# Moving four small steps of a batch pipeline between VectorE, ScalarE and GpSimd

## The chip, the cores and the metric

The kernel runs on one core of a Trainium2 chip. A core has five engines that run their own instruction queues and wait for each other only through semaphores: TensorE (PE in the profile), VectorE (DVE), ScalarE (ACT), GpSimd (POOL) and SyncE (SP), which only starts transfers here. The metric is the time of one execution on the device, in microseconds; less is better.

## What is computed

One transformer block over 32 sequences of 256 tokens with 128 features, in fp32. A layer norm with modulation and a gated linear attention come first, then a second layer norm with modulation (result `h`), and on `h` a feed-forward part with its own attention and a mixture of four experts. The change touches only the attention and the routing of that second part:

```
a = rmsnorm(h, norm1_w)
q = rope(a @ Wq.T);  latent = layernorm(a @ Wdkv.T);  k = rope(latent @ Wuk.T);  v = latent @ Wuv.T
p = softmax(causal(q @ k.T) / sqrt(8))                     # 16 heads of 8
r = h + (p @ v) @ Wo.T
m = rmsnorm(r, norm2_w);  expert = argmax(m @ gate_w.T + gate_b)
out = x + gb * (r + expert's two layers on m)
```

## The kernel before

The first part (`linear_attention`) runs over 16 pairs of sequences up to about 450 us. Then `feed_forward` runs over the 32 batches in turns, in a software pipeline of eight stages: in turn i, batch i+4 is in the stage NORM, i+3 in PROJ, i+2 in STACK, i+1 in MAXI, i in PROB, i-1 in LATE, i-2 in TAIL and i-3 in ROUTE. Turns -4 to 33 are run, turns 6 to 26 in a loop. Each engine has a `body` that goes through eight slots (j = 0 to 7) and issues, in the order written there, what falls into each slot for each stage; no scheduler reorders it. So the order on an engine is that of its `body`, and an instruction that waits holds up all behind it on its engine. After the turns come the tiles of the experts (up to about 1320 us) and the output.

Tokens lie on the 128 partitions, so a batch is two tiles of 128 rows. What matters of a turn:

- NORM (L1349 to L1353, L1405 to L1409): layer norm and modulation to `h`, kept in `r_res`; ScalarE squares and sums its rows, GpSimd makes `s1r` (one over the root mean square), DVE scales the rows by it in slot 7 into `a1` (L1407), and PE transposes `a1` in the next turn's slot 0.
- PROJ and STACK: PE projects the queries (slot 2) and keys (slot 6), with heads down the partitions and 256 tokens along the row, once plain and once with the halves swapped. `rotate` on DVE multiplies these by cosine and sine into `rt1` and `rt2` (L1266, L1267), `rotated` on GpSimd adds them into `rt` (L1045). The sum is then split into three bf16 parts: ScalarE rounds it (`part`, L1129), DVE takes the rest (`rest_of`, L1273), ScalarE rounds that (L1129), DVE takes the last (`last_part`, L1333), and SyncE stores each part (`part_store`, L937). For the keys this falls into slots 0 to 2 of the turn after (stage STACK), for the queries into slots 4 to 6.
- MAXI: PE makes the scores in twelve groups of 512 columns into two banks of PSUM in turn (`scores_for_max`, L1564 to L1576), DVE reduces each to its rows' negated maxima in `nm` (`maximum`, L1249). The table `MAXIMA` says which groups fall into which slot; the first of a slot goes ahead of the slot's other chains on PE, the others behind. A group waits until the one two before it is reduced.
- PROB, slots 0 and 1: `largest_in_parts` on DVE splits the 32 maxima of a row into three bf16 parts (L1279 to L1285: cast, remainder, cast, remainder), PE transposes them (L1631), ScalarE copies them out (L1163), SyncE stores them (L952) and loads them as further rows of the queries (L960). In SyncE's list that load stands behind the stores of the keys' parts.
- PROB from slot 4 and LATE up to slot 3: PE makes the scores again, now with the maxima subtracted (`scores_for_exp`, L1528 and L1532), ScalarE takes the exponential (L1117), GpSimd sets the keys behind the query to zero (`keys_after_queries`, L1037, called a mask below), and PE multiplies by the values (L1551).
- TAIL: the attention's output is added to `r_res` (L1400); in slot 5 DVE copies the tokens' numbers beside the rows (L1374) and scales the rows by `s2r` (L1376).
- ROUTE, slot 6: GpSimd writes the rows with two indirect stores (L1084) to their expert's region.

## Time and profile before

| | us |
|---|---|
| median of 3 runs (lowest, highest) | 1386.12 (1385.27, 1390.16) |
| the profiled execution | 1385.11 |
| its span, first to last instruction | 1383.3 |
| DVE busy over the span | 1035.6 (75%) |
| PE busy over the span | 1080.0 (78%) |
| ScalarE, GpSimd busy | 624.7, 625.0 (45% each) |

The share of busy time is a mean over stages, so it is read stage by stage and turn by turn. In the views below a row of the timeline gives the start and the length of an instruction and, in brackets, how long its engine had been idle and who ended that. "issue" is time in which the engine waited for nothing that the profile shows. PEld is PE's load of weights. A time after "<-" in a row of groups is idle time, by who ended it.

### The profile page before, as it was taken

The page shows a single profiled execution, that of the slowest core. Times are in us where ns is not written, and L with a number is a line of the kernel's source. Part 1 is how long each engine was busy: PE and PEld are TensorE (multiplying, and loading weights), DVE is VectorE, ACT ScalarE, POOL GpSimd, SP SyncE. Part 2 cuts the span into 40 slices and gives each one's busy share as a digit, 9 for nine tenths or more (in the row PEclk, how much of TensorE's full clock was granted, in tenths as well). Part 3 has the DMA queues.
Part 4 walks back from the last instruction along what each step waited for, and adds up shares of the span by engine and source line. Part 5 has one row for each costly group of instructions (what it writes and reads, how often), then busy time and mean ns, then how long its engine had stood idle before and what let it go on. Part 6 is the DMA issues. An engine that isn't in the chain of part 4 may idle for free.

```text
span 1383.3 us, 34129 instructions
## 1 busy us (share of the span) xinstructions
PE 1080.0 (78%) x9664; PEld 769.9 (56%) x9664; DVE 1035.6 (75%) x2752; ACT 624.7 (45%) x1489; POOL 625.0 (45%) x896
## 2 busy tenths in 40 slices
PE   3768888888884379888888888888888873999950
PEld 1456455554643246656555565655565652999950
DVE  2858787787874379988988988988989853555547
ACT  2423544545441126555555555555555551444420
POOL 0522222122223436666666666666666543344420
PEclk9979999999996579999999999999999985999985
DMA  7100000000000354334334434434434400121138
GB/s 216 34 5 5 8 4 8 4 8 4 8 4 4 67 113 103 89 88 103 93 88 101 95 85 100 92 87 98 97 92 90 89 12 27 53 59 57 55 97 236
DMA packets 112770, 92.43 MB, mean 67 GB/s; under 512 B 12739, under 2 KB 104547, under 8 KB 109318
## 3 DMA queue, kind: packets, MB, share of 16 engines
q1 hardware_dynamic: 108358, 82.75, 25.4%
q0 software_dynamic: 4352, 8.96, 2.0%
q8 instruction: 28, 0.46, 0.1%
q14 instruction: 32, 0.26, 0.1%
HBM read 51.44 MB, written 39.44 MB: 66 GB/s over the span
## 4 chain that ended last, share of the span: by engine, by line
PE 23%; DVE 20%; issue 12%; ACT 4%; DMA 3%; POOL 3%; DVEq 1%; ACTq 0%; SPq 0%; POOLq 0%
PE PS L1739 5%; PE PS L1726 5%; DVE nm L1249 4%; DVE a L1407 2%; PE PS L1551 2%; ACT pexp L1117 2%; PE PS L1668 2%; DVE rt L1267 1%; PE PS L1576 1%; DMA o_sb<-y_dram 1%; PE PS L1736 1%; PE PS L1515 1%; PE PS L1571 1%; PE PS L1669 1%; DVE xn L1353 1%
## 5 line engine op out<-in xcount | busy, mean ns | idle before, releaser
L1249 DVE TENSOR_REDUCE nm<-PS 128x2 f32<-128x512 f32 (+1 forms) x384 | 255.0, 683 | 37.4 <-PE PS L1576 27.1
L1117 ACT ACTIVATE pexp<-PS 128x512 f32<-128x512 f32 x384 | 215.1, 596 | 141.3 <-PE PS L1528 95.1
L1037 POOL TENSOR_SCALAR_AFFINE_SELECT pexp<-pexp 128x512 f32<-128x512 f32 x256 | 167.4, 654 | 158.7 <-ACT pexp L1117 158.1
L1551 PE MATMUL PS<-pexp,v 128*32 128x256 f32 (+1 forms) x2048 | 111.1, 335 | 1.0 <-ACT o_sb L1123 0.6
L1100 POOL DMA_INDIRECT y_dram<-rt,to x68 | 65.3, 961 | 102.1 <-ACT rt L1208 81.8
L1576 PE MATMUL PS<-ks,qs 128*128 128x256 bf16 x512 | 97.7, 273 | 0.0
L1571 PE MATMUL PS<-above_sb,ident_b 128*128 128x256 bf16 x256 | 71.4, 279 | 27.0 <-DVE nm L1249 22.7
L564 PE MATMUL PS<-qg_bd,kg 128*128 128x512 f32 x128 | 59.4, 607 | 26.9 <-DVE sg L429 25.1
L1528 PE MATMUL PS<-qs,ks 128*128 128x256 bf16 x512 | 79.9, 277 | 0.2 <-DMA qs<-negmax_dram 0.2
L221 POOL TENSOR_SCALAR ln_ve<-ln_mv 128x4 f32<-128x4 f32 x16 | 3.7, 230 | 168.8 <-DVE ln_mv L367 168.8
L1551 PEld LDWEIGHTS PS<-pexp,v 128*32 128x32 f32 x2048 | 54.0, 110 | 45.5 <-issue 20.2
L1739 PE MATMUL PS<-pexp 128*128 128x128 f32 x544 | 76.9, 285 | 0.0
L1726 PE MATMUL PS<-o_sb,pexp 128*128 128x128 f32 x544 | 75.3, 281 | 0.0
L1084 POOL DMA_INDIRECT rows_dram<-a,row_at x64 | 64.7, 1011 | 20.3 <-issue 16.8
L237 POOL TENSOR_TENSOR x_res<-x_res,yg 128x512 f32 (+1 forms) x16 | 20.3, 1268 | 108.7 <-DVE yg L403 108.7
L1515 PE MATMUL PS<-ident_sb,a 128*128 128x128 f32 x128 | 28.4, 305 | 52.5 <-DVE a L1407 41.2
L1213 ACT ACTIVATE pexp<-PS 128x512 f32<-128x512 f32 x68 | 40.6, 598 | 59.8 <-PE PS L1739 34.8
L1739 PEld LDWEIGHTS PS<-pexp 128*128 128x128 f32 x544 | 67.5, 195 | 0.0
L550 PE MATMUL PS<-wvg,hT 128*128 128x512 f32 x128 | 59.1, 604 | 9.7 <-DVE og L472 9.7
L1726 PEld LDWEIGHTS PS<-o_sb,pexp 128*128 128x128 f32 x544 | 66.2, 192 | 0.5
L1469 DVE COPY pexp<-w 128x512 f32 x68 | 29.2, 430 | 46.9 <-PE PS L1739 25.5
L319 ACT ACTIVATE sq<-PS 128x1024 f32<-128x1024 f32 x16 | 16.4, 1025 | 104.5 <-PE PS L593 104.5
(236 smaller groups left out, 2937.4 us busy)
## 6 DMA issues: line engine op xcount, KB each, us to landing
parts_dram<-parts SPq DMA_DIRECT2D x64, 192.0 KB, 2.1
qs<-parts_dram SPq DMA_DIRECT2D x32, 384.0 KB
ks<-parts_dram SPq DMA_DIRECT2D x32, 384.0 KB
parts_dram<-parts SPq DMA_DIRECT2D x64, 128.0 KB, 1.8
pexp<-rows_dram SPq DMA_DIRECT2D x68, 64.5 KB, 1.8
mod_bc<-rowmod_dram SPq DMA_DIRECT2D x32, 128.0 KB, 3.0
parts_dram<-parts SPq DMA_DIRECT2D x64, 64.0 KB, 1.5
o_sb<-y_dram SPq DMA_DIRECT2D x16, 256.0 KB, 4.1
```

Of the source, the lines that this page charges most:

```text
L564: pe.matmul(PS[:, 4 + j, :], kg[:, j * P:(j + 1) * P], qg_bd[:, j, :, :].rearrange("p h t -> p (h t)"), start=True, stop=True).then_inc(S[ ...
L1037: pool.affine_select(out=buf, in_=buf, compare_op=ALU.is_ge, fill=0.0, base=0, pattern=[[0, 4], [1, P]], channel_multiplier=-1).then_inc(S ...
L1084: pool.indirect_dma_start(rows_dram[:, :], bass.IndirectOffsetOnAxis(row_at[:, t:t + 1], 0), a2[s.par][:, t, :], None).then_inc(rows_out, 16)
L1100: pool.indirect_dma_start(y_dram[:, :], bass.IndirectOffsetOnAxis(to[n.c % 4][:, 0:1], 0), ys[n.c % 4][:, :], None).then_inc(y_out[n.c % 4 ...
L1117: act.activation(pexp[:, hg % 2, x * 512:(x + 1) * 512], PS[:, PB[g % 2], :], ACT.Exp, scale=float(MD) ** -0.5).then_inc(S["prob_ready"], 1)
L1249: dve.tensor_reduce(to, PS[:, XB[g % 2], :].rearrange("p (h k) -> p h k", h=heads), AX.X, ALU.max, negate=True)\
L1528: mm = pe.matmul(bank[:, c * T:(c + 1) * T], k[:, 4 * hg + 2 * x + c, 0:P], q[:, 4 * hg + 2 * x + c, :], start=True, stop=True)
L1551: mm = pe.matmul(PS[32 * c:32 * c + 32, OB, o], v1[s.par][:, kt, rd, e, c, :], pexp[:, hg % 2, pr], start=(kt == 0 and e == 0), stop=(kt = ...
L1571: pe.matmul(bank.rearrange("p (h k) -> p h k", h=2)[:, :, P:2 * P], ident_b[:, :], above[:, :].unsqueeze(1).broadcast_to([P, 2, P]), start ...
L1576: mm = pe.matmul(bank[:, c * T:(c + 1) * T], q[:, h, P:2 * P], k[:, h, :], start=False, stop=True, skip_group_check=True)
L1726: mm = pe.matmul(bank, hidT[n.par][:, m, :], w2_now[n.par][:, m, :], start=False, stop=(m == HT - 1))
L1739: mm = pe.matmul(PS[:, HB[n.par], m * P:(m + 1) * P], w1_now[n.par][:, m * P:(m + 1) * P], xsT[n.par][:, :], start=False, stop=True, skip_ ...
```

## The change

Six edits, all in `feed_forward`:

1. The row scaling of `a1` goes from DVE to ScalarE, the engine that squares these rows, in the same slot 7, as two copies with a scale.
2. The tokens' numbers (`a2`'s last column) are written by GpSimd in slot 6, as a product with ones, and no longer by DVE in slot 5.
3. `largest_in_parts` goes from DVE (slot 0 of stage PROB) to GpSimd (slot 7 of stage MAXI, so at the end of the turn before). The casts become products with a broadcast one.
4. `nm` has three buffers in place of one, and `maximum` waits for the remainder (`n_r1`) of three batches before.
5. A rotation is one product of 512 elements over the joined cosine and sine (`rope`) in place of two of 256.
6. `MAXIMA` is spread anew: two groups in slot 0, and one in slot 3.

```diff
-    MAXIMA = ((0,), (1,), (2, 3), (4, 5), (6, 7), (8, 9), (10, 11), ())
+    MAXIMA = ((0, 1), (2,), (3, 4), (5,), (6, 7), (8, 9), (10, 11), ())
...
-        rt1 = sb("rt1", [P, 2, T])
-        rt2 = sb("rt2", [P, 2, T])
+        rt12 = sb("rt12", [P, 2, 2, T])
+        rt1, rt2 = rt12[:, :, 0, :], rt12[:, :, 1, :]
...
-        nm = sb("nm", [P, TB, MH])
+        nm = [sb(f"nm{n}", [P, TB, MH]) for n in range(3)]
...
+            def largest_in_parts(s):
+
+                wait(pool, "max_ready", s)
+                wait(pool, "nTp", s + -1)
+                apart(pool)
+                one_each = keep1[:, 0:1].unsqueeze(1).broadcast_to([P, TB, MH])
+                pool.tensor_tensor(nparts[:, :, 0, :], nm[s.par][:, :, :], one_each, ALU.mult).then_inc(S["n_0"], 1)
+                wait(pool, "n_0", s)
+                pool.tensor_tensor(nr[:, :, :], nm[s.par][:, :, :], nparts[:, :, 0, :], ALU.subtract).then_inc(S["n_r1"], 1)
+                wait(pool, "n_r1", s)
+                pool.tensor_tensor(nparts[:, :, 1, :], nr[:, :, :], one_each, ALU.mult).then_inc(S["n_1"], 1)
+                wait(pool, "n_1", s)
+                pool.tensor_tensor(nparts[:, :, 2, :], nr[:, :, :], nparts[:, :, 1, :], ALU.subtract)\
+                    .then_inc(S["n_ready"], 1)
...
+                    if j == 6 and on_(TAIL):
+                        s = i + TAIL
+                        if not isinstance(s.n, int) or s.n > 2:
+                            pool.wait_ge(rows_out, 16 * TB * (s.n + -2))
+                        apart(pool)
+                        pool.tensor_tensor(a2[s.par][:, :, D], token[:, bass.ts(s.n, TB)], keep1[:, 0:TB], ALU.mult).then_inc(S["number_ready"], 1)
...
+                    if j == 7 and on_(MAXI):
+                        largest_in_parts(i + MAXI)
...
+                    if j == 7 and on_(NORM):
+                        s = i + NORM
+                        wait(act, "f_rstd2", s)
+                        wait(act, "a1Tp", s + -1)
+                        apart(act)
+                        for t in range(TB):
+                            act.activation(a1[:, t, :], r_res[:, bass.ts(s.n, TB), :][:, t, :],
+                                           ACT.Copy, scale=s1r[:, t:t + 1]).then_inc(S["a1_ready"], 1)
...
-                wait(dve, "n_ready", s + -1)
+                wait(dve, "n_r1", s + -3)
...
-                dve.tensor_tensor(rt1[:, x, :], PS[:, WB, 0:T], rope_cos[:, :], ALU.mult).then_inc(S["rt1_ready"], 1)
-                dve.tensor_tensor(rt2[:, x, :], PS[:, WB, T:2 * T], rope_sin[:, :], ALU.mult).then_inc(S["rt2_ready"], 1)
+                dve.tensor_tensor(rt12[:, x, :, :], PS[:, WB, :].rearrange("p (c t) -> p c t", c=2), rope[:, :, :], ALU.mult)\
+                   .then_inc(S["rt2_ready"], 1)
...
-                    if j == 0 and on_(PROB):
-                        largest_in_parts(i + PROB)
...
-                        dve.tensor_copy(a2[s.par][:, :, D], token[:, bass.ts(s.n, TB)]).then_inc(S["number_ready"], 1)
...
-                    if j == 7 and on_(NORM):
-                        s = i + NORM
-                        wait(dve, "f_rstd2", s)
-                        wait(dve, "a1Tp", s + -1)
-                        for t in range(TB):
-                            dve.tensor_scalar(a1[:, t, :], r_tile(s, t), s1r[:, t:t + 1], None, ALU.mult)\
-                               .then_inc(S["a1_ready"], 1)
```

How the rows stand then. First GpSimd from slot 6 of a turn to slot 1 of the next, before. AFFINE_SELECT is a mask, the DMA row the indirect stores, `rt` the sum of the rotated keys; the number of a line is that of the program the rows are from.

```order
L1037 AFFINE_SELECT pexp<-pexp 128x4x128
L1084 DMA rows_dram<-a_0,row_at 33792x129 x2
L891 REGISTER_ALU
L1037 AFFINE_SELECT pexp<-pexp 128x512
L1045 TENSOR_TENSOR rt<-rt 128x256
L891 REGISTER_ALU
L1037 AFFINE_SELECT pexp<-pexp 128x4x128
```

And the same place now.

```order
L1036 AFFINE_SELECT pexp<-pexp 128x4x128
...
L1090 TENSOR_TENSOR a_1<-token,keep 128x2
L1105 DMA rows_dram<-a_0,row_at 33792x129 x2
L890 REGISTER_ALU
L1036 AFFINE_SELECT pexp<-pexp 128x512
...
L1045 TENSOR_TENSOR nparts<-nm,keep 128x2x16
L1047 TENSOR_TENSOR nr<-nm,nparts 128x32
L1049 TENSOR_TENSOR nparts<-nr,keep 128x2x16
L1051 TENSOR_TENSOR nparts<-nr,nparts 128x2x16
L1058 TENSOR_TENSOR rt<-rt 128x256
```

The tokens' numbers stand ahead of the indirect stores, and the four operations on the maxima between the second mask and `rt`.

Next DVE around the boundary of two turns (slot 7, then slot 0), before: the rotation of the keys, the attention's output `on`, the row scaling, the maxima's parts, the first maximum, and `rest_of`.

```order
L1266 TENSOR_TENSOR rt<-PS,rope_cos_sb 128x256
L1267 TENSOR_TENSOR rt<-PS,rope_sin_sb 128x256
L1257 RECIPROCAL rec<-PS 128x32
L1260 TENSOR_TENSOR on<-PS,rec 128x256
L1407 REGISTER_ALU
L1407 TENSOR_SCALAR a<-r_res,s1r 128x128
...
L1279 CAST nparts<-nm 128x2x16
L1281 TENSOR_TENSOR nr<-nm,nparts 128x32
L1283 CAST nparts<-nr 128x2x16
L1285 TENSOR_TENSOR nparts<-nr,nparts 128x2x16
L891 ISA
L1249 TENSOR_REDUCE nm<-PS 128x4
L1273 TENSOR_TENSOR rr<-rt,parts 128x256
```

And now.

```order
L1295 TENSOR_TENSOR rt<-PS,rope_sb 128x512
L890 REGISTER_ALU
L1286 RECIPROCAL rec<-PS 128x32
L1289 TENSOR_TENSOR on<-PS,rec 128x256
L890 ISA
L1278 TENSOR_REDUCE nm<-PS 128x4
L890 REGISTER_ALU
L1278 TENSOR_REDUCE nm<-PS 128x4
L1302 TENSOR_TENSOR rr<-rt,parts 128x256
```

Six operations are gone between `on` and `rest_of`, and a second maximum stands there, which came after `rest_of` before.

## Rows read from the trace of the kernel before

In rows 1 and 2 the columns are the stretch, its length, then for PE, PEld, DVE, ACT and POOL the busy time with the number of instructions, PE's granted clock as a share, the share of the DMA engines, and GB/s.

**Rows 1.** Busy time by engine in the stage of the batches: columns below

```profile
450.00:1160.00 710.00, 579.71 (x5824) 398.17 (x5824) 590.64 (x1728) 376.00 (x1056) 434.98 (x702) 0.95 0.38 87
```

**Rows 2.** The same view for one settled turn

```profile
778.80:799.20 20.40, 17.45 (x185) 12.05 (x183) 18.41 (x54) 11.67 (x33) 13.68 (x23) 1.00 0.44 94
```

**Rows 3.** Timeline of GpSimd: start us, us, engine, line, operation, what ended idle time

```profile
778.40 0.64 POOL L1037 TENSOR_SCALAR_AFFINE_SELECT pexp<-pexp 128x512 f32<-128x512 f32 x1 [0.29 <-ACT pexp L1117]
779.22 1.06 POOL L1084 DMA_INDIRECT rows_dram<-a,row_at  x1 [0.18 <-issue]
...
781.55 0.65 POOL L1037 TENSOR_SCALAR_AFFINE_SELECT pexp<-pexp 128x512 f32<-128x512 f32 x1
782.15 0.75 POOL L1045 TENSOR_TENSOR rt<-rt 128x256 f32<-128x256 f32 x1
...
787.82 0.69 POOL L1037 TENSOR_SCALAR_AFFINE_SELECT pexp<-pexp 128x512 f32<-128x512 f32 x1 [0.43 <-ACT pexp L1117]
...
794.15 0.69 POOL L1030 TENSOR_TENSOR s2r<-s2e,mhalf 128x2 f32<-128x2 f32 x1 [0.15 <-POOL s2e L1027]
794.81 0.73 POOL L1045 TENSOR_TENSOR rt<-rt 128x256 f32<-128x256 f32 x1
...
798.81 0.64 POOL L1037 TENSOR_SCALAR_AFFINE_SELECT pexp<-pexp 128x512 f32<-128x512 f32 x1 [0.30 <-ACT pexp L1117]
```

**Rows 4.** Timeline of PE and ScalarE in the second half of the turn

```profile
791.32 0.61 PE L1528 MATMUL PS<-qs,ks 128*128 128x256 bf16 x4
...
795.66 0.42 ACT L1129 ACTIVATE parts<-rt 128x256 bf16<-128x256 f32 x1 [2.16 <-POOL rt L1045]
...
797.56 1.09 ACT L1117 ACTIVATE pexp<-PS 128x512 f32<-128x512 f32 x2
```

**Rows 5.** Waits, 600 to 1000 us: total us, times, longest us

```profile
PEld PS L1528 <- DMA qs<-negmax_dram: 0.6, 3, 0.2
```

**Rows 6.** Timeline of DVE and SyncE around the keys' last part

```profile
785.02 0.41 DVE L1273 TENSOR_TENSOR rr<-rt,parts 128x256 f32<-128x256 f32 x1
...
787.59 0.42 DVE L1333 TENSOR_TENSOR parts<-rr,parts 128x256 bf16<-128x256 f32 x1
...
788.75 0.29 SPq L960 DMA_DIRECT2D qs<-negmax_dram  x1
```

**Rows 7.** Groups on DVE, 600 to 1000 us: busy us, mean ns, idle before

```profile
L1249 DVE TENSOR_REDUCE nm<-PS 128x2 f32<-128x512 f32 (+1 forms) x236 | 156.5, 682 | 19.1 <-PE PS L1576 15.7 <-PE PS L1568 0.4 <-issue 0.3
L1407 DVE TENSOR_SCALAR a<-r_res,s1r 128x128 f32 (+1 forms) x38 | 24.9, 695 | 0.0
...
L1266 DVE TENSOR_TENSOR rt<-PS,rope_cos_sb 128x256 f32<-128x256 f32 x39 | 16.3, 417 | 0.0
...
L1374 DVE COPY a<-token 128x2 f32 (+1 forms) x20 | 11.1, 554 | 7.4 <-POOL s2r L1030 7.3 <-issue 0.2
L1279 DVE CAST nparts<-nm 128x32 bf16<-128x32 f32 x19 | 10.6, 560 | 0.0
...
L1285 DVE TENSOR_TENSOR nparts<-nr,nparts 128x32 bf16<-128x32 f32 x19 | 3.6, 192 | 0.7
```

**Rows 8.** Groups on GpSimd by shape, whole program, same columns

```profile
L1045 POOL TENSOR_TENSOR rt<-rt 128x256 f32<-128x256 f32 x64 | 47.2, 738 | 12.2 <-DVE rt L1267 12.1
...
L237 POOL TENSOR_TENSOR x_res<-x_res,yg 128x512 f32 x12 | 15.2, 1268 | 59.4 <-DVE yg L403 59.4
...
L1027 POOL TENSOR_SCALAR s1e<-s 128x2 f32<-128x2 f32 x32 | 6.2, 194 | 3.6 <-ACT sqj L1135 1.0
```

**Rows 9.** Timeline of two stretches in which DVE meets GpSimd's masks

```profile
1090.14 0.64 POOL L1037 TENSOR_SCALAR_AFFINE_SELECT pexp<-pexp 128x512 f32<-128x512 f32 x1 [0.77 <-ACT pexp L1117]
...
1090.50 0.55 DVE L1273 TENSOR_TENSOR rr<-rt,parts 128x256 f32<-128x256 f32 x1
...
1121.88 1.80 POOL L1037 TENSOR_SCALAR_AFFINE_SELECT pexp<-pexp 128x512 f32<-128x512 f32 x3
1121.94 1.80 DVE L1285 TENSOR_TENSOR nparts<-nr,nparts 128x32 bf16<-128x32 f32 x1
```

More of the change, by code:

```diff
@@ L653, in sb @@
         return ctx.enter_context(nc.sbuf_tensor(name, shape, dt))
-    rope_cos = sb("rope_cos_sb", [P, T])
-    rope_sin = sb("rope_sin_sb", [P, T])
+    rope = sb("rope_sb", [P, 2, T])
     above_f = sb("above_f", [P, P])
@@ L688, in feed_forward_constants @@
     b20 = sb("b20", [P, NE * (HID + D) // P])
-    LOADS = [(rope_cos, "rope_cos"), (rope_sin, "rope_sin"), (above_f, "above"), (wq2, "wq2"), (wuk2[0:LAT, :], "wuk2"),
+    LOADS = [(rope[:, 0, :], "rope_cos"), (rope[:, 1, :], "rope_sin"), (above_f, "above"), (wq2, "wq2"), (wuk2[0:LAT, :], "wuk2"),
              (cum_keep, "first_of_four"), (wdkv, "wdkv"), (wuv[0:LAT, :], "wuv"), (wo2, "wo2"), (n1w, "n1w"), (n2w, "n2w"),
@@ L703, in feed_forward_constants @@
     fills += [(wuk2[LAT:P, :], 0.0), (wuv[LAT:P, :], 0.0)]
-    return {"rope_cos": rope_cos, "rope_sin": rope_sin, "above_f": above_f, "above": above, "ident_b": ident_b, "cum_keep": cum_keep,
+    return {"rope": rope, "above_f": above_f, "above": above, "ident_b": ident_b, "cum_keep": cum_keep,
             "wq2": wq2, "wuk2": wuk2, "wdkv": wdkv, "wuv": wuv, "wo2": wo2, "n1w": n1w,
@@ L709, in feed_forward_constants @@
             "keep1": keep1, "rows_of": rows_of, "b20": b20,
-            "names": ("rope_cos", "rope_sin", "above_f", "above", "ident_b", "cum_keep", "wq2", "wuk2",
+            "names": ("rope", "above_f", "above", "ident_b", "cum_keep", "wq2", "wuk2",
                       "wdkv", "wuv", "wo2", "n1w", "n2w", "lng", "lnb", "gw",
@@ L751, in feed_forward @@
         r_res = sb("r_res", [P, B * TB, D])
-        (rope_cos, rope_sin, above_f, above, ident_b, cum_keep, wq2, wuk2,
+        (rope, above_f, above, ident_b, cum_keep, wq2, wuk2,
          wdkv, wuv, wo2, n1w, n2w, lng, lnb, gw,
@@ L872, in feed_forward @@
                "la_ready": TB, "max_mm": 12, "max_ready": 12, "prob_mm": 12, "prob_ready": 12, "diag_ready": 8,
-               "pv_done": 4, "o_ready": 2, "v_ready": 2, "rt1_ready": 2, "rt2_ready": 2,
+               "pv_done": 4, "o_ready": 2, "v_ready": 2, "rt2_ready": 2,
                "rt_ready": 2, "p0_ready": 2, "rr1_ready": 2, "p1_ready": 2, "parts_ready": 2, "t_sq": TB, "a2_ready": TB,
@@ L876, in feed_forward @@
         NAMES = ("f_stats f_mean f_eps f_rstd f_xn f_scaled h_ready2 f_sq f_eps2 f_rstd2 a1_ready a1Tp a1T_ready lat_mm "
-                 "la_stats la_mean la_eps la_rstd la_ready laTp laT_ready q_mm k_mm rt1_ready rt2_ready rt_ready p0_ready rr1_ready "
+                 "la_stats la_mean la_eps la_rstd la_ready laTp laT_ready q_mm k_mm rt2_ready rt_ready p0_ready rr1_ready "
                  "p1_ready parts_ready v_mm v_ready max_mm max_ready n_0 n_r1 n_1 n_ready nTp nT_ready prob_mm prob_ready "
@@ L1038, in keys_after_queries @@
                                    pattern=[[0, 4], [1, P]], channel_multiplier=-1).then_inc(S["diag_ready"], 1)
+            def largest_in_parts(s):
[11 more added lines that the diff above has]
+                    .then_inc(S["n_ready"], 1)
             def rotated(s, x):
-                wait(pool, "rt1_ready", s, x + 1)
                 wait(pool, "rt2_ready", s, x + 1)
@@ L1245, in maximum @@
             def maximum(s, g):
[L1246 removed]
+                wait(dve, "n_r1", s + -3)
                 wait(dve, "max_mm", s, g + 1)
[L1248 removed]
+                to, heads = (nm[s.par][:, 0, 4 * g:4 * g + 4], 4) if g < 4 else (nm[s.par][:, 1, 2 * g - 8:2 * g - 6], 2)
                 dve.tensor_reduce(to, PS[:, XB[g % 2], :].rearrange("p (h k) -> p h k", h=heads), AX.X, ALU.max, negate=True)\
@@ L1273, in rest_of @@
                 dve.tensor_tensor(rr[:, x, :], rt[:, x, :], parts[:, 0, x, :], ALU.subtract).then_inc(S["rr1_ready"], 1)
-            def largest_in_parts(s):
-                wait(dve, "max_ready", s)
-                wait(dve, "nTp", s + -1)
-                dve.tensor_copy(nparts[:, :, 0, :], nm[:, :, :]).then_inc(S["n_0"], 1)
-                wait(dve, "n_0", s)
-                dve.tensor_tensor(nr[:, :, :], nm[:, :, :], nparts[:, :, 0, :], ALU.subtract).then_inc(S["n_r1"], 1)
-                wait(dve, "n_r1", s)
-                dve.tensor_copy(nparts[:, :, 1, :], nr[:, :, :]).then_inc(S["n_1"], 1)
-                wait(dve, "n_1", s)
-                dve.tensor_tensor(nparts[:, :, 2, :], nr[:, :, :], nparts[:, :, 1, :], ALU.subtract)\
-                   .then_inc(S["n_ready"], 1)
             def choose(s):
```

1 line of the change is left out of this document (removed).

## The prediction

> **What bounds the kernel now.** I began with the stages. The turns over the 32 batches run from about 450 to 1160 us, half of the span, and the change touches only them. There DVE and PE are each busy for over four fifths [rows 1]. In one settled turn DVE is busy 18.41 of 20.40 us and PE 17.45 [rows 2], so the share alone names neither: if DVE's work vanished, PE would still need 17.5.
>
> Next the waits and the order of time. All times below are those of the turn that runs on GpSimd from 778.40 to 798.81, 20.41 us. In its first half, DVE goes through its list with hardly a gap, and the others wait for it. In its second half there is a chain over three engines. PE's scores for the exponentials start at 791.32. ScalarE makes the exponentials. GpSimd masks them, makes `s2r` at 794.15 and adds the rotated queries at 794.81. ScalarE, idle for 2.16 us until then, rounds them at 795.66, and by 797.56 it reaches the exponentials that GpSimd masks at 798.81 [rows 3, 4]. Those pieces follow each other without slack: from 791.32 to 798.81 is 7.49 us, and whatever delays 791.32 delays the next turn.
>
> What releases 791.32? Mostly PE's own queue. But the scores also need the negated maxima that SyncE fetches at 788.75 (L960), and in 3 of the some 20 turns between 600 and 1000 us they already waited for that transfer, 0.2 us at most [rows 4, 5]. So the transfer lands about 0.2 us before it is needed (estimate; bounds 0 and 0.4). L960 stands in SyncE's queue behind the store of the keys' last part, which waits for `last_part` on DVE at 787.59 [rows 6].
>
> **The change part by part.**
>
> *DVE gives up work.* Per turn: two row scalings of 0.695 us, the token copy 0.554, the first cast 0.560, and a remainder, cast and remainder of about 0.19 each (the rest of L1279 to L1285) [rows 7]. That is 1.39 + 0.55 + 0.56 + 0.57 = 3.07 us. The rotation's two products of 0.417 become one of 512 elements, which is about a maximum over 512 elements (0.682) [rows 7]: 0.15 less than the two together, and less than that where they overlap; twice a turn. I cost this relief at little, because of what comes next.
>
> *The row scaling on ScalarE.* Two copies with a scale, 128x128 each, cost about 0.3 each, an estimate from the 0.42 of one of 256 columns [rows 4]. They stand in slot 7 behind its exponentials, in a stretch where ScalarE waits for PE's next scores. Hidden. PE's transposes of `a1` come about 0.7 us earlier; the maxima g0 and g1, which the new table puts there in a row, use that up. The transposes of the maxima (L1631) on PE end up where they were, since g2 must wait for the reduction of g0.
>
> *The token number on GpSimd.* One 128x2 product, about 0.2 us, as the small operation of that size (0.194) [rows 8], with 0.7 as the far end if it cost what the power does, between the mask at 778.40 and the two indirect stores.
>
> *The maxima's parts on GpSimd.* Four dependent operations of 32 elements. The rows give 0.738 us at 256 elements and 1.268 at 512, so 2.07 ns an element and 0.21 us fixed: 0.27 each [rows 8]. Each waits for the one before, 0.15 us as `s2r` for `s2e` [rows 3]. So 4 x 0.27 + 3 x 0.15 = 1.53. Below, 0.194 each would make it 1.2; above, the power takes 0.69 for two columns [rows 3], but it is another function; I take 0.4 each as the end, which makes 2.0.
>
> Where do they stand? Between the mask at 781.55 and the sum of the rotated keys (`rt`) at 782.15, in a stretch where GpSimd has no gap worth the name from 778.40 on (the second indirect store is like the first) [rows 3]. So `rt` starts 0.20 + 1.53 = 1.73 us later. Cover: after `rt` ScalarE needs 0.85 until it rounds (794.81 to 795.66), 0.42 to round, and 0.1 to hand over (estimate), so `rest_of` could start at 782.15 + 1.37 = 783.52. DVE came only at 785.02. The slack is 1.50. It is used up: `rest_of` starts at 785.25. DVE is early by then, thanks to the relief, and waits. Up to `last_part` the same operations follow as before, 787.59 - 785.02 = 2.57 [rows 6], so `last_part` would start at 787.82.
>
> *The collision.* At 787.82 GpSimd starts the next mask [rows 3]. Its time hangs on PE and ScalarE, and by the above they keep theirs. An operation of DVE with two inputs in SBUF does not run beside such a mask: at 1090.50 `rest_of` met one that had begun at 1090.14, and took 0.55 us in place of 0.41, ending 0.27 after it. At 1121.94 a remainder of 0.19 took 1.80 beside three masks in a row [rows 9]. So if `last_part` comes between 787.82 and 788.47, it ends at 788.47 + 0.27 = 788.74, against 788.00 before. L960 and its landing follow by 0.74. Less the slack of 0.2, the scores start 0.54 us late, and so does the next turn. This is a plateau: whatever GpSimd's new work costs from 1.73 up to 2.4 us, the price is the same.
>
> When DVE is the first, the row is milder. The mask at 787.82 overlaps `last_part`, which was running, and takes 0.69 against 0.64, 0.05 more [rows 3, 6]. The Trainium skill, SBUF — State Buffer, section "SBUF: two separate sides", has the first comer keep the shared port pair for its whole instruction. By that rule the mask at 787.82 would have ended at 788.00 + 0.64 = 788.64 and not 788.51, 0.13 us later; if the end of the mask set the turn, that would be 27 x 0.13 = 3.5 us in the case without collision. The trace does not bear that half of the rule out, the other half it does.
>
> *The token number off DVE.* The scalings of `a2` move up to where the copy stood. The copy takes 0.554 for two columns because the `rt` of 794.81 runs beside it [rows 3, 7]. Now the scaling meets that `rt`, and ends as before. No gain.
>
> *How many turns.* GpSimd has the indirect stores from turn 3, and keys to rotate up to turn 29: 27 turns. 27 x 0.54 = 14.6. In the others GpSimd has room; I cost them at nothing. The profiled execution took 1385.11 us with its span of 1383.3; with the sum 1399.7. The median of the runs is 1.0 above: **1401 us**.
>
> **The rivals.**
>
> *A: `last_part` slips in ahead of the mask.* GpSimd's work costs 1.2 to 1.7 instead of 1.73, which 0.05 less for an operation would do. Then the turn moves by last_part's own shift, from -0.3 to +0.2 less slack: -0.25 to +0.05 us, 27 times, 1379 to 1388, likeliest 1385. For it: the margin in my sum is nil, and each of its terms is good to 0.05. Against it: four operations with a strided or broadcast operand and a 16-bit output are more likely above the line than below. 0.24.
>
> *B: faster, DVE was the bound.* If GpSimd's additions find room (because its front half moves earlier with ScalarE), what is next is PE: its queue could start the scores at 790.9 to 790.7 in place of 791.32, since DVE reaches everything earlier. 27 x 0.4 to 0.6 = 11 to 16 us: 1370 to 1375. It decides once the new GpSimd work stays under 1.3 us in effect. For it: DVE's 18.41 of 20.40, and 3 us leave it. Against it: GpSimd has no gap between 778.40 and 783.5. 0.20. A full microsecond a turn (1358) I give no share of its own.
>
> *C: two masks in a row.* If GpSimd is late enough that the masks close up, a DVE operation waits for both, as the 1.80 us row shows: 0.65 more a turn, 27 x 1.2 = 32: 1418. It needs GpSimd 0.6 later than I have it. 0.08.
>
> **How the numbers follow.** Forecast 0.48, its own range 1395 to 1406 (0.34 to 0.74 a turn, for a slack of 0.4 to 0). To hold 8 in 10 the range leaves out C and about half of B: 1372 to 1408. What a measurement of this kernel can tell from no change is 0.5%, 6.9 us: 1379.2 to 1393.0. Faster: B 0.20 and a little of A 0.02. Same: the rest of A, 0.22, and the forecast's low edge, 0.03. Slower: 0.45 of the forecast and C, 0.53.
>
> **What would show it.** The turn in the new profile: 20.9 to 21.0 us for the forecast, 20.1 to 20.5 for A, under 20.05 for B. DVE's busy time falls to some 15.5 a turn in all cases. The four new GpSimd operations at 0.27 with gaps of 0.15. DVE idle before `rest_of` of the keys, released by ScalarE, about 0.8. `last_part` of the keys at 0.8 to 0.9 us instead of 0.41. PE's scores waiting for the transfer of the maxima in most turns. The forecast is wrong if `last_part` keeps its 0.41, or if the scores' start is again set by PE's queue.

## The result, and the profile after

The changed kernel took **1374.24 us** in the median of 6 runs (1373.22 to 1379.75), beside 1386.25 (1385.27 to 1390.56) of the kernel before. The ratio is **0.991, 95% interval 0.989 to 0.994**: 12 us faster, where 1401 us and slower was forecast. The profiled execution took 1373.22 us, its span 1371.0.

Busy time in the whole stage, to be read beside [rows 1], and in two turns, beside [rows 2]; columns as there:

```profile
450.00:1160.00 710.00, 573.52 (x5825) 400.30 (x5825) 527.91 (x1461) 394.29 (x1121) 472.19 (x867) 0.95 0.39 88
```

```profile
768.50:788.30 19.80, 17.34 (x184) 12.12 (x182) 16.36 (x45) 12.27 (x36) 14.54 (x28) 1.00 0.41 96
788.30:808.80 20.50, 16.78 (x181) 11.85 (x179) 16.25 (x45) 11.62 (x34) 14.32 (x27) 1.00 0.38 87
```

VectorE is relieved (18.41 us in a turn became 16.4) and GpSimd took it up (13.68 became 14.5). That is less relief than forecast (some 15.5 us): in part because the two scalings of `a2`, which now meet GpSimd's sum, take 0.49 us each in the mean, where they took 0.28 before. The two turns differ by 0.7 us, which before they did not.

The chain that ended last, shares by engine, of the page before and of the page after:

```profile
PE 23%; DVE 20%; issue 12%; ACT 4%; DMA 3%; POOL 3%; DVEq 1%; ACTq 0%; SPq 0%; POOLq 0%
```

```profile
PE 18%; issue 14%; POOL 12%; DVE 8%; DMA 7%; ACT 6%; SPq 1%; POOLq 1%; ACTq 1%; DVEq 0%
```

The critical work moved from VectorE to GpSimd and the transfers. One settled turn after, from the mask at 768.26 on, shows the ring that the forecast named (timeline; `negmax` and `nparts` are the maxima and their parts):

```profile
768.26 0.64 POOL L1036 TENSOR_SCALAR_AFFINE_SELECT pexp<-pexp 128x512 f32<-128x512 f32 x1 [0.27 <-ACT pexp L1138]
...
768.86 0.20 POOL L1090 TENSOR_TENSOR a<-token,keep 128x2 f32<-128x2 f32 x1
...
769.35 1.06 POOL L1105 DMA_INDIRECT rows_dram<-a,row_at  x1 [0.29 <-issue]
...
772.29 0.25 POOL L1045 TENSOR_TENSOR nparts<-nm,keep 128x32 bf16<-128x32 f32 x1
...
772.62 0.24 POOL L1047 TENSOR_TENSOR nr<-nm,nparts 128x32 f32<-128x32 f32 x1
...
773.26 0.25 POOL L1051 TENSOR_TENSOR nparts<-nr,nparts 128x32 bf16<-128x32 f32 x1
773.46 0.72 POOL L1058 TENSOR_TENSOR rt<-rt 128x256 f32<-128x256 f32 x1
...
774.67 0.43 DVE L1302 TENSOR_TENSOR rr<-rt,parts 128x256 f32<-128x256 f32 x1 [0.27 <-ACT parts L1150]
...
777.26 0.43 DVE L1349 TENSOR_TENSOR parts<-rr,parts 128x256 bf16<-128x256 f32 x1
...
777.62 0.64 POOL L1036 TENSOR_SCALAR_AFFINE_SELECT pexp<-pexp 128x512 f32<-128x512 f32 x1 [0.47 <-ACT pexp L1138]
...
778.42 0.29 SPq L959 DMA_DIRECT2D qs<-negmax_dram  x1
...
780.64 0.61 PE L1534 MATMUL PS<-qs,ks 128*128 128x256 bf16 x4
```

Measured from the turn's first mask, before [rows 3, 4, 6] and after:

| from the mask, us | before | forecast | after |
|---|---|---|---|
| `rt` of the keys starts | 3.75 | 5.48 | 5.20 |
| `rest_of` (rr) starts | 6.62 | 6.85 | 6.41 |
| `last_part` starts | 9.19 | 9.42 | 9.00 |
| GpSimd's next mask starts | 9.42 | 9.42 | 9.36 |
| SyncE's load of the maxima | 10.35 | 11.09 | 10.16 |
| scores for the exponentials | 12.92 | 13.46 | 12.38 |

`last_part` is 0.36 us **ahead** of the mask and keeps its 0.43 us; it was forecast to meet it. Waits, 600 to 1000 us, beside [rows 5]:

```profile
DVE rr L1302 <- ACT parts L1150: 8.9, 20, 0.8
...
PE PS L1534 <- DMA qs<-negmax_dram: 7.3, 15, 0.8
```

VectorE now waits for the rounded keys in each of the 20 turns, TensorE for the maxima's landing in 15. In the last of each three turns of the loop the ring is longer. The same stretch there:

```profile
793.71 0.72 POOL L1058 TENSOR_TENSOR rt<-rt 128x256 f32<-128x256 f32 x1 [0.37 <-issue]
...
795.10 0.42 DVE L1302 TENSOR_TENSOR rr<-rt,parts 128x256 f32<-128x256 f32 x1 [0.80 <-ACT parts L1150]
...
797.53 0.64 POOL L1036 TENSOR_SCALAR_AFFINE_SELECT pexp<-pexp 128x512 f32<-128x512 f32 x1
797.59 0.60 DVE L1342 CAST row_at<-rowf 128x2 uint32<-128x2 f32 x1
798.10 0.41 DVE L1349 TENSOR_TENSOR parts<-rr,parts 128x256 bf16<-128x256 f32 x1
```

GpSimd's `rt` starts 0.37 us late for no reason but "issue" (the turn is the end of the loop's body), and the cast of `row_at`, 0.17 us elsewhere, stands behind a mask and takes 0.60. In the kernel before, `rt` has no such gap. That is the collision, on the operation ahead of the one that the forecast had, and in one turn of three. In one more turn, at the loop's start, `last_part` itself stood behind a mask:

```profile
614.46 0.64 POOL L1036 TENSOR_SCALAR_AFFINE_SELECT pexp<-pexp 128x512 f32<-128x512 f32 x1 [0.45 <-ACT pexp L1138]
```

```profile
614.59 0.78 DVE L1349 TENSOR_TENSOR parts<-rr,parts 128x256 bf16<-128x256 f32 x1 [0.31 <-issue]
```

It ended at 615.37, 0.27 us after the mask, which is the price that the forecast had named. A simple sign of the collision is the mean time of the cast, between 600 and 1000 us, before and after:

```profile
L1326 DVE CAST row_at<-rowf 128x2 uint32<-128x2 f32 x20 | 3.4, 169 | 2.5
```

```profile
L1342 DVE CAST row_at<-rowf 128x2 uint32<-128x2 f32 x19 | 5.8, 303 | 2.4
```

**Where the 12 us come from.** The starts of SyncE's loads of the maxima (L960 before, L959 after), one a turn, cut the span. The lead-in is the time from the first scaling of weights by VectorE (442.52 before, 442.04 after) to the first of these loads (508.51, 501.25). Loads 7 to 28 are 21 settled turns: 625.00 to 1054.01 before, 616.13 to 1041.80 after.

| stretch | before | after | gain |
|---|---|---|---|
| first part of the program | 442.5 | 442.0 | 0.5 |
| lead-in | 66.0 | 59.2 | 6.8 |
| loads 1 to 7 | 116.5 | 114.9 | 1.6 |
| loads 7 to 28, a turn | 20.43 | 20.27 | 3.3 in all |
| loads 28 to 32, last rows stored | 108.4 | 106.7 | 1.6 |
| tiles of the experts, to the last `y` | 172.5 | 175.1 | -2.6 |
| to the end | 48.4 | 47.4 | 1.0 |

More than half lies in turns that the forecast cost at nothing. The rows there, first VectorE and SyncE before:

```profile
458.63 0.48 DVE L1407 TENSOR_SCALAR a<-r_res,s1r 128x128 f32<-128x128 f32 x2 [6.94 <-POOL s1r L1030]
459.03 0.17 DVE L1412 CAST b_parts<-b 128x20 bf16<-128x20 f32 x1
```

```profile
460.07 0.38 SPq L927 DMA_DIRECT2D bias_dram<-b_parts  x1
...
463.02 0.37 SPq L944 DMA_DIRECT2D mod_bc<-rowmod_dram  x1
```

then the same after:

```profile
451.13 0.17 DVE L1418 CAST b_parts<-b 128x20 bf16<-128x20 f32 x1
...
452.18 0.38 SPq L926 DMA_DIRECT2D bias_dram<-b_parts  x1
...
456.32 0.37 SPq L943 DMA_DIRECT2D mod_bc<-rowmod_dram  x1
...
458.41 0.69 ACT L1214 ACTIVATE a<-r_res,s1r 128x128 f32<-128x128 f32 x2 [1.30 <-POOL s1r L1029]
```

Before, the row scaling waited 6.94 us at the head of VectorE's queue. Behind it stood the split of the biases, which SyncE's queue waits for, and behind that in SyncE's queue the next batch's modulation rows (`mod_bc`). With the scaling on ScalarE, nothing stands behind it there that anyone needs, and `mod_bc` comes 6.7 us sooner.

### The profile page after: what moved, and what is told of

It reads as the page before. It is cut to its first block, busy times and chain, and to the rows that moved or that the text cites. A ratio compares the mean times of both kernels' runs of the same rounds, so it can differ in the third digit from the quotient of the medians.

```text
span 1371.0 us, 34018 instructions
## 1 busy us (share of the span) xinstructions
PE 1076.1 (78%) x9664; PEld 770.8 (56%) x9664; DVE 969.5 (71%) x2464; ACT 642.8 (47%) x1553; POOL 658.1 (48%) x1056
## 4 chain that ended last, share of the span: by engine, by line
PE 18%; issue 14%; POOL 12%; DVE 8%; DMA 7%; ACT 6%; SPq 1%; POOLq 1%; ACTq 1%; DVEq 0%
PE PS L1745 5%; PE PS L1732 5%; ACT pexp L1138 4%; DMA qs<-negmax_dram 3%; POOL rt L1058 3%; POOL rows_dram L1105 2%; POOL pexp L1036 2%; PE PS L1742 1%; DVE nm L1278 1%; ACT parts L1150 1%; PE PS L1534 1%; DMA rt<-rowmod_dram 1%; DMA o_sb<-y_dram 1%; PE PS L1557 1%; PE PS L1521 1%
## 5 line engine op out<-in xcount | busy, mean ns | idle before, releaser
L1036 POOL TENSOR_SCALAR_AFFINE_SELECT pexp<-pexp 128x512 f32<-128x512 f32 x256 | 164.0, 641 | 111.3 <-ACT pexp L1138 110.4
L1534 PE MATMUL PS<-qs,ks 128*128 128x256 bf16 x512 | 83.0, 278 | 12.3 <-DMA qs<-negmax_dram 11.0
L564 PE MATMUL PS<-qg_bd,kg 128*128 128x512 f32 x128 | 59.1, 604 | 26.9 <-DVE sg L429 25.1
L1150 ACT ACTIVATE parts<-rt 128x256 bf16<-128x256 f32 x64 | 26.7, 416 | 97.6 <-POOL rt L1058 97.5
L550 PE MATMUL PS<-wvg,hT 128*128 128x512 f32 x128 | 60.8, 619 | 9.7 <-DVE og L472 9.7
L1475 DVE COPY pexp<-w 128x512 f32 x68 | 32.7, 481 | 49.8 <-PE PS L1745 34.2
L319 ACT ACTIVATE sq<-PS 128x1024 f32<-128x1024 f32 x16 | 16.4, 1025 | 103.9 <-PE PS L593 103.9
```

The costliest lines, as they stand in the source:

```text
L550: pe.matmul(PS[:, 4 + j, :], hT[:, j * P:(j + 1) * P], wvg[:, :], start=True, stop=True)\
L1036: pool.affine_select(out=buf, in_=buf, compare_op=ALU.is_ge, fill=0.0, base=0, pattern=[[0, 4], [1, P]], channel_multiplier=-1).then_inc(S ...
L1534: mm = pe.matmul(bank[:, c * T:(c + 1) * T], k[:, 4 * hg + 2 * x + c, 0:P], q[:, 4 * hg + 2 * x + c, :], start=True, stop=True)
```

## The experiments

**Theory R**: the loop turn is the ring GpSimd, ScalarE, `rest_of`, `last_part`, SyncE's load, scores; what GpSimd is given costs time, the new table gives some back, and the rest of the gain is the place of the row scaling in VectorE's queue. **Rival D**: VectorE was the bound, and its relief is the gain. Each was run in five rounds beside the kernel before; ratios are to that one. Its medians were 1388.53 us beside the first four kernels, 1386.82 beside the next four and 1385.03 beside the last four. "Loop" is loads 7 to 28 by 21, and "lead-in" is as above; both are read from one profiled execution of each kernel.

| kernel | median us | ratio, 95% interval | lead-in | loop |
|---|---|---|---|---|
| the change | 1374.24 | 0.991 (0.989 to 0.994) | 59.2 | 20.27 |
| parts_on_dve | 1374.18 | 0.990 (0.988 to 0.992) | 60.6 | 20.36 |
| scaling_on_dve | 1383.67 | 0.997 (0.996 to 0.999) | 67.9 | 20.30 |
| number_on_dve | 1365.28 | 0.984 (0.982 to 0.986) | 58.9 | 19.94 |
| old_table | 1382.58 | 0.996 (0.994 to 0.998) | 59.2 | 20.45 |
| parts_behind_rt | 1367.81 | 0.987 (0.984 to 0.989) | 60.2 | 19.94 |
| load_ahead | 1363.29 | 0.984 (0.982 to 0.987) | 59.3 | 19.86 |
| two_more_operations | 1380.47 | 0.996 (0.994 to 0.997) | 59.1 | 20.53 |
| three_mends | 1350.41 | 0.974 (0.972 to 0.976) | 60.7 | 19.21 |
| before_scaling_on_scalar | 1378.79 | 0.995 (0.993 to 0.997) | 60.2 | 20.36 |
| before_biases_ahead | 1382.21 | 0.998 (0.996 to 0.999) | 60.8 | 20.43 |
| before_load_ahead | 1387.70 | 1.002 (1.000 to 1.003) | 67.0 | 20.44 |
| mends_parts_on_dve | 1371.87 | 0.990 (0.987 to 0.992) | 60.3 | 20.03 |

The lead-in of the kernel before, 66.0 us, comes again as 67.0 and 67.9 in the two others that have its order there, and as 58.9 to 60.8 in all the rest, so it repeats within some 2 us.

### One part undone at a time

**parts_on_dve**: the maxima's parts back on VectorE, in slot 0 as before.

```diff
-                pool.tensor_tensor(nparts[:, :, 0, :], nm[s.par][:, :, :], one_each, ALU.mult).then_inc(S["n_0"], 1)
...
-                    if j == 7 and on_(MAXI):
-                        largest_in_parts(i + MAXI)
...
+                dve.tensor_copy(nparts[:, :, 0, :], nm[s.par][:, :, :]).then_inc(S["n_0"], 1)
...
+                    if j == 0 and on_(PROB):
+                        largest_in_parts(i + PROB)
```

> The changed kernel with one part undone: the maxima's parts are again four operations of DVE at the head of slot 0 (on the new buffers of nm), everything else as changed. In the changed kernel the settled turn is a ring over GpSimd (mask, number, indirect stores, mask, four operations on the maxima, rt), ScalarE, DVE's rest_of and last_part, SyncE, the landing of the maxima and PE's scores; two turns of three take some 19.9 to 20.1 us, the third 20.8. THEORY R (the ring binds): rt starts 1.17 us earlier, DVE's idle time before rest_of goes, the parts fill the 1.39 us in which DVE waits for PE's first scores, so settled turns become 0.1 to 0.4 shorter and the time is 1366 to 1374. THEORY D (DVE's relief is what paid): DVE has 1.1 us more in each of 32 turns, time 1380 to 1390.

Measured: no difference from the change, 1374.18 us. That is R's upper end, but R missed in the turn, which was to be 0.1 to 0.4 us shorter and is 0.09 longer, though `rt` starts as early as before. D missed too. So in this kernel neither engine is the cheap place for them. On VectorE the groups of lines from 600 to 1000 us are

```profile
L1293 DVE TENSOR_TENSOR nr<-nm,nparts 128x32 f32<-128x32 f32 x20 | 12.5, 624 | 0.7
L1295 DVE CAST nparts<-nr 128x32 bf16<-128x32 f32 x20 | 11.0, 552 | 0.7
L1291 DVE CAST nparts<-nm 128x32 bf16<-128x32 f32 x20 | 8.9, 446 | 1.2 <-issue 1.2
L1297 DVE TENSOR_TENSOR nparts<-nr,nparts 128x32 bf16<-128x32 f32 x20 | 6.4, 319 | 0.7
```

so 1.94 us a turn, since they now run beside GpSimd's masks and sum.

**scaling_on_dve**: the row scaling of `a1` back in VectorE's slot 7.

```diff
-                            act.activation(a1[:, t, :], r_res[:, bass.ts(s.n, TB), :][:, t, :],
-                                           ACT.Copy, scale=s1r[:, t:t + 1]).then_inc(S["a1_ready"], 1)
...
+                            dve.tensor_scalar(a1[:, t, :], r_tile(s, t), s1r[:, t:t + 1], None, ALU.mult)\
+                               .then_inc(S["a1_ready"], 1)
```

> The changed kernel with the row scaling of a1 back on DVE in slot 7. THEORY R: DVE has 1.25 us more between `on` and the first maximum, where it now idles 1.39 us for PE, but PE gets a1 later and starts the first scores some 0.5 us later; the ring does not pass there. 1373 to 1379, with any loss in the turns in which the pipeline fills. THEORY D: 1.25 us more a turn, 1384 to 1392.

Measured: 1383.67 us, which is nearer to D than to R, but not for D's reason. The loop is as it was (20.30 beside 20.27), and the lead-in is back at 67.9. Both ranges missed; R had the wrong size, since it had not yet counted the lead-in. The loop is no measure of VectorE's work alone: it has more to do here, but no mask meets the cast of `row_at` (171 ns in the mean, against 303).

**number_on_dve**: the token number back on VectorE.

```diff
-                        pool.tensor_tensor(a2[s.par][:, :, D], token[:, bass.ts(s.n, TB)], keep1[:, 0:TB], ALU.mult).then_inc(S["number_ready"], 1)
...
+                        dve.tensor_copy(a2[s.par][:, :, D], token[:, bass.ts(s.n, TB)]).then_inc(S["number_ready"], 1)
```

> The changed kernel with the tokens' numbers written by DVE in slot 5 again. THEORY R: the ring loses the operation and its issue, 0.2 to 0.35 us a turn, and DVE's copy hides in the time that the scaling of a2 waits for GpSimd's rt: 27 turns, 1365 to 1371. THEORY D: DVE has 0.2 to 0.5 more a turn, 1376 to 1388.

Measured: 1365.28 us, 9 less, and 0.33 us a turn. In the rows above GpSimd's first store starts 0.45 us after the mask has ended (768.90 to 769.35); in [rows 3] it was 0.18 (779.04 to 779.22). So the 0.20 us product takes 0.27 us of GpSimd's time, and all of it goes into the ring. The turn gains a little more than that because the collision goes as well: the cast of `row_at` takes 169 ns in the mean again, and the last of three turns falls most, from 20.76 to 20.27 us.

**old_table**: the maxima in the old slots.

```diff
-    MAXIMA = ((0, 1), (2,), (3, 4), (5,), (6, 7), (8, 9), (10, 11), ())
+    MAXIMA = ((0,), (1,), (2, 3), (4, 5), (6, 7), (8, 9), (10, 11), ())
```

> The changed kernel with the old spread of the maxima over the slots. THEORY R: the number of operations between rest_of and last_part stays the same, so the ring stays; 1372 to 1378. THEORY D (the second maximum in slot 0 fills DVE's idle time and is what makes the relief count): 1379 to 1388.

Measured: 1382.58 us and 20.45 us a turn, D's range and R's miss. The table alone is worth 0.18 us a turn, which is the whole gain of the loop. Its waits:

```profile
PE PS L1577 <- DVE nm L1278: 25.9, 39, 1.0
...
DVE rr L1302 <- ACT parts L1150: 19.5, 19, 1.3
```

VectorE waits for the late rotated keys for 1.0 us a turn (0.45 with the new table), and TensorE twice a turn for a maximum (11.7 us, 19 times with the new table). The new table lets a maximum run while `rt` is late. But there is a second difference, and it is the forecast's collision:

```profile
L1342 DVE CAST row_at<-rowf 128x2 uint32<-128x2 f32 x19 | 10.4, 548 | 2.4
```

With the old table a mask catches the cast in 18 of 19 turns, with the new one in 6. `last_part` then starts 8.35 us after the turn's first indirect store (771.41 to 779.76), where it is 7.91 in the changed kernel (769.35 to 777.26). Either way D's reading, relief of VectorE, is not what the rows show: one is a fill for a wait that the change itself makes, the other a mask that falls later against VectorE's list. How the 0.18 us divides between the two was not tested.

### The ring shortened and lengthened

**parts_behind_rt**: GpSimd makes the maxima's parts after the sum of the keys and not ahead of it.

```diff
                         rotated(i + STACK, 1)
+                    if j == 0 and on_(PROB):
+                        largest_in_parts(i + PROB)
...
-                    if j == 7 and on_(MAXI):
-                        largest_in_parts(i + MAXI)
```

> The changed kernel with the four operations on the maxima moved on GpSimd from in front of the rotated keys' sum rt to just behind it (start of slot 0). THEORY R (the settled turn is a ring through GpSimd's rt, ScalarE, rest_of, last_part, SyncE, the landing of the maxima and PE's scores): rt starts 1.17 us earlier, DVE no longer waits 0.3 to 0.8 us for it, a turn gets 0.2 to 0.5 shorter: 1360 to 1369. THEORY D (only DVE's or PE's amount of work counts): 1372 to 1377.

Measured: 1367.81 us, 19.94 a turn. VectorE's wait for the keys is gone from the waits, and the third turn is no longer slow (20.02, 19.85 and 19.94 by place in the loop, against 20.08, 19.97 and 20.76).

**load_ahead**: SyncE fetches the maxima ahead of the store of the keys' last part.

```diff
                     part_store(i + STACK, 1, 1)
-                    part_store(i + STACK, 1, 2)
...
                                  maxima.rearrange("o a h t -> (o a) (h t)")).then_inc(negmax_in, 16)
+                if on_(STACK):
+                    part_store(i + STACK, 1, 2)
```

> The changed kernel with SyncE's load of the maxima issued before, not behind, the store of the keys' last part. THEORY R: the load no longer waits for last_part; it lands some 1 us earlier, PE's scores are set by PE's own queue, 0.2 to 0.5 a turn: 1360 to 1369, and PE no longer waits for the landing. THEORY D: 1372 to 1377.

Measured: 1363.29 us, 19.86 a turn. TensorE never waits for the landing, and its product with `wuv`, which had waited 3.6 us for the rotation's product on VectorE, now waits more:

```profile
PE PS L1661 <- DVE rt L1296: 12.4, 20, 0.6
```

**two_more_operations**: more dependent products of 32 elements on GpSimd ahead of the keys' sum. The expectation is for two, 0.64 us in all; the kernel holds only **one** more, 0.32 us: the first part is made from a copy of the maxima.

```diff
-                pool.tensor_tensor(nparts[:, :, 0, :], nm[s.par][:, :, :], one_each, ALU.mult).then_inc(S["n_0"], 1)
+                pool.tensor_tensor(nr[:, :, :], nm[s.par][:, :, :], one_each, ALU.mult).then_inc(S["n_c"], 1)
+                wait(pool, "n_c", s)
+                pool.tensor_tensor(nparts[:, :, 0, :], nr[:, :, :], one_each, ALU.mult).then_inc(S["n_0"], 1)
```

> The changed kernel with two more dependent operations of the same size ahead of the split of the maxima on GpSimd, 0.32 us each, so 0.64 a turn. The output stays the same. THEORY R: all of it goes into the ring, and last_part now falls behind the start of the mask in slot 2, so it takes 0.8 to 0.9 us and not 0.42: 0.6 to 0.85 a turn, 1388 to 1396. If GpSimd has slack there: 1372 to 1378. If the ring holds but the mask does not block: 0.64 a turn or less, up to 1391, with last_part at 0.42.

Measured: 1380.47 us, 20.53 a turn. The trace has five operations of 0.24 us where the changed kernel has four, so the sum comes 0.32 us later against the mask ahead of them:

```profile
777.73 0.24 POOL L1045 TENSOR_TENSOR nr<-nm,keep 128x32 f32<-128x32 f32 x1
...
779.22 0.72 POOL L1060 TENSOR_TENSOR rt<-rt 128x256 f32<-128x256 f32 x1
```

The ranges above are for twice that, so this run decides less between them. Of the 0.32 us, 0.26 comes through: nearly all of it goes into the ring, as R has it, and GpSimd has no slack there. The same turn has `last_part` and the mask nearly together:

```profile
783.02 0.42 DVE L1351 TENSOR_TENSOR parts<-rr,parts 128x256 bf16<-128x256 f32 x1
783.06 0.87 POOL L1036 TENSOR_SCALAR_AFFINE_SELECT pexp<-pexp 128x512 f32<-128x512 f32 x1 [0.26 <-ACT pexp L1140]
```

`last_part` was first by 0.04 us and the mask paid: 0.87 us in place of 0.64. This row says more about the forecast than the total does. From this turn's first mask (773.71), `rt` starts at 5.51, just where the forecast had put it (5.48), and even so `last_part` comes at 9.31 and the mask at 9.35. The cast of `row_at` is caught in 7 of 19 turns, as in the changed kernel in 6. Whether there is a plateau, a price that stays the same from 1.73 to 2.4 us of new work, this run does not settle.

**three_mends**: number_on_dve, parts_behind_rt and load_ahead together.

> The changed kernel with the numbers back on DVE, the maxima's parts behind rt and the load ahead of the store. THEORY R: the ring is opened at three places, so what is next decides: PE, 17.3 us busy a turn, with its waits for DVE. 19.3 to 19.7 a turn, 1345 to 1362. THEORY D: no better than the numbers on DVE alone, 1365.

Measured: **1350.41 us**, 0.974 (0.972 to 0.976) of before: the fastest version here, 24 us under the change, at 19.21 us a turn, a little under R's 19.3. What bounds it is again VectorE and TensorE in turn:

```profile
DVE nm L1273 <- PE PS L1570: 29.3, 21, 1.5
...
PE PS L1656 <- DVE rt L1290: 15.1, 20, 0.9
```

### Parts of the change put into the kernel before

**before_scaling_on_scalar**: the edit of scaling_on_dve the other way round, on the kernel before.

> The kernel before with one edit: the two row scalings of a turn go from VectorE to ScalarE, nothing else. Theory R (the scaling's place in VectorE's program is what cost the time: what stood behind it there, the split of the biases and with it the load of the next turn's modulation rows, waited 6.94 us for the row factor): the two lead-in turns are 6 to 8 us shorter (59 to 61 us from the first weights of the second part to the first store of maxima's parts, against 66), the 21 loop turns stay at 20.3 to 20.5 each, in all 1377 to 1381 us. Rival D (it is the total work of VectorE that counts: 0.86 us off every one of 32 turns): each loop turn falls by 0.4 to 0.9, in all 1355 to 1372 us. Rival N (it gained only beside the other parts of the change): within 2 us of before.

Measured: 1378.79 us, lead-in 60.2, loop 20.36. R holds in each number: half of the change's gain comes with this edit alone, most of it from the lead-in, and the loop gains only 0.07 us a turn. That 0.07 is not the whole worth of VectorE's relief, for the move makes a collision of its own:

```profile
L1334 DVE CAST row_at<-rowf 128x2 uint32<-128x2 f32 x19 | 8.1, 426 | 2.4
```

The cast took 169 ns in the kernel before; now a mask catches it in 15 of 19 turns, since the mask comes 7.9 to 8.3 us after the turn's first indirect store and no longer 8.6. What the relief would give without it, no run shows.

**before_biases_ahead**: no work moves to another engine; only the five operations on the biases stand ahead of the row scaling.

```diff
+                    if j == 7 and isinstance(i.n, int) and i.n == BATCH_TURNS[0]:
+                        split_biases()
                     if j == 7 and on_(NORM):
                         s = i + NORM
                         wait(dve, "f_rstd2", s)
...
-                if isinstance(i.n, int) and i.n == BATCH_TURNS[0]:
-                    split_biases()
```

> The kernel before with one edit: in the one lead-in turn where VectorE splits the biases, the five operations stand ahead of the row scaling and not behind it; no operation is added, removed or given to another engine. Theory R (place in the queue): the biases' store goes out about 7 us sooner, so do the loads behind it and the modulation rows of the next turn; the next normalised rows then wait for VectorE's own statistics, still behind the scaling, so that only 3 to 6 us of the 7 come through: the lead-in 60 to 63 us against 66, in all 1380 to 1384 us. Rival D (work, not place): nothing moves, lead-in 65 to 66.5, within 1 us of before.

Measured: 1382.21 us; lead-in 60.8, loop unchanged at 20.43. (The median falls by less than the lead-in; the profiled execution came to the lead-in 2.0 us later than before's, at 444.5, where no edit is.) Rows of VectorE and of SyncE:

```profile
454.48 0.18 DVE L1422 CAST b_parts<-b_rem 128x20 bf16<-128x20 f32 x1
460.58 0.48 DVE L1409 TENSOR_SCALAR a<-r_res,s1r 128x128 f32<-128x128 f32 x2 [5.92 <-POOL s1r L1030]
```

```profile
454.69 0.38 SPq L927 DMA_DIRECT2D bias_dram<-b_parts  x1
...
458.67 0.37 SPq L944 DMA_DIRECT2D mod_bc<-rowmod_dram  x1
```

The scaling waits as it did, with nothing behind it that SyncE needs. So place in the queue is **shown** as the cause of 5 of the lead-in's 7 us. In the time of the runs the edit is worth 2.8 us (the interval gives 1 to 5).

**before_load_ahead**: the edit of load_ahead on the kernel before.

> The kernel before with one edit: on SyncE the third store of the queries' parts stands behind the load of the maxima's parts and not ahead of it (the edit of load_ahead, there worth some 10 us from the changed kernel). Theory R (before, TensorE met that load late only three times in 20 turns, by 0.6 us in all; the load became the last wait only with the change): within 3 us of before either way, loop turn 20.3 to 20.5. Rival L (the load held the turn in both kernels, unseen behind other waits): 1374 to 1381 us, loop turn 20.1 or less.

Measured: 1387.70 us, no gain (1.000 to 1.003); loop 20.44. The load became the last wait only with the change. (The store in question is that of the keys' last part, where the text above says the queries'.)

**mends_parts_on_dve**: the changed kernel with the load ahead, and with both the number and the maxima's parts on VectorE.

> three_mends (1350 us) with the splitting of the maxima back on VectorE: the changed kernel with the number and the splitting on VectorE and the load ahead. Theory R (with GpSimd's chain no longer the last, VectorE's work in the turn is what is left, so its four operations, 0.7 us and their blocking by GpSimd, now count): loop turn 19.5 to 20.0 against 19.21, in all 1358 to 1372 us. Rival S (as in parts_on_dve, where the same undoing changed nothing): within 3 us of three_mends, 1347 to 1354 us.

Measured: 1371.87 us, 20.03 a turn, 21 us above three_mends. R holds in the time, and its turn is just above its range. Once GpSimd's chain is not the last, the parts are worth 0.8 us a turn on GpSimd. VectorE and GpSimd in one turn:

```profile
708.18 0.73 POOL L1044 TENSOR_TENSOR rt<-rt 128x256 f32<-128x256 f32 x1
708.34 1.21 DVE L1288 TENSOR_TENSOR nr<-nm,nparts 128x32 f32<-128x32 f32 x1
708.86 0.63 POOL L1037 TENSOR_SCALAR_AFFINE_SELECT pexp<-pexp 128x512 f32<-128x512 f32 x1
```

A subtraction of 32 elements takes 1.21 us because it stands behind the sum and the mask; the maximum behind it follows at 709.91.

## Why the prediction was wrong

**What bounds.** The ring was right: it is the chain of waits after (TensorE waits for the landing in 15 of 20 turns; VectorE is idle before `rest_of` for 0.45 us in the mean, where 0.8 was forecast), and three edits that shorten it gain (number_on_dve, parts_behind_rt, load_ahead). The fourth, parts_on_dve, does not, since it puts 1.94 us of VectorE's work ahead of `rest_of`.

**The step that failed** is the forecast's central one, that `last_part` would start at or after the mask and pay for it: 9.42 us after the turn's first mask for both. It started at 9.00 and the mask at 9.36, so in two turns of three there was no collision, which is the mechanism of rival A. Two terms of the sum were too large. The first is that for the maxima's parts, "4 x 0.27 + 3 x 0.15 = 1.53". The rows show 0.24 to 0.25 each and 0.08 between them, 772.29 to 773.46 with `rt` behind: 1.17 us. The fixed part had been fitted to larger operations, and the gap taken from `s2e` and `s2r`, which read two columns. The number was the other way, 0.27 for 0.20, and `rt` came 1.45 us later, not 1.73. The second is the way from `rt` to `rest_of`, which took 1.21 us, not 1.37. Together 0.44 us, and from `rest_of` to `last_part` 2.59 as forecast (2.57). As the sum had no margin, each alone was enough to tip it: in two_more_operations `rt` stood where the forecast had it, and `last_part` was still first, by 0.04 us. The text had said that A needs 0.05 less an operation, and given it half the forecast's chance. Where a collision did happen, its price was right: 0.27 us beyond the mask's end (614.59).

The slack before the scores was probably under-sized as well: with the 2.18 us that the load takes in the chain after, the load of 788.75 would have landed at 790.93, 0.39 us ahead of 791.32 and not 0.2 (an estimate; in other turns it took longer). Both errors point the same way.

**"In the others GpSimd has room; I cost them at nothing"** was the second error and the larger in time: of the 12 us, 6.8 come from the lead-in. The forecast asked there only what GpSimd would lose. It did not ask what stood behind the row scaling in VectorE's queue. The rows for it were in the trace before: 6.94 us idle, released by `s1r`, with the biases right behind. "Hidden" was true of the scaling in the loop (0.69 us for the two on ScalarE, 0.6 forecast), but it missed what the move frees.

**The table** was read as using up what the earlier transposes gave. It is worth 0.18 us a turn, and in all 6 us by the two ratios (8 by the two medians). It fills VectorE's wait for the keys and puts the mask behind the cast in two turns of three; the forecast had asked for neither.

**The collision** came on `row_at` in one turn of three. SyncE's load starts there 10.10 us after the first indirect store (789.18 to 799.28), and 9.71 in such a turn of number_on_dve (783.15 to 792.86), where the cast is not caught: 0.4 us, so some 0.13 us a turn in the mean (estimate).

**The rivals.** The measured time lies in B's 1370 to 1375, but not by B's way: its turn was to be under 20.05 us and is 20.27, and the relief brought 0.07 us a turn in before_scaling_on_scalar, with a collision of its own in it. That the time fell into B's range is chance: it takes the lead-in's 6.8 us, which B did not have. A had the loop right: 20.1 to 20.5 a turn, -0.25 to +0.05 (measured -0.16; 27 x 0.16 = 4.3 us). A and the lead-in's 6.8 give 1375.

**Open** are the 2.6 us that the tiles of the experts lose, though no edit touches them. Those tiles take 172.5 to 173.7 us in before, scaling_on_dve, before_biases_ahead, before_load_ahead and parts_on_dve, and 174.8 to 177.0 in the nine other kernels. The traces show one difference, at TensorE's load of weights for the second layer's bias, from 1170 to 1300 us, before and after.

```profile
PEld PS L1724 <- issue: 1.3, 2, 1.1
```

```profile
PEld PS L1730 <- issue: 3.7, 15, 1.1
```

In the first five kernels it is idle for "issue" 2 or 3 times, 1.3 to 1.8 us in all, in the nine others 14 to 16 times, 3.4 to 4.9 us. Why it is, no run shows.
